# VectorE's order in an attention layer: a low part moved between the two maxima of the next score fill

**Profiler page.** One profiled execution on the slowest core, in us unless ns is written; L12 is line 12 of the kernel. 1 busy time (PEld: TensorE's weight loads), 2 busy tenths in 40 slices (PEclk: granted clock), 3 DMA queues, 4 the chain that ended last, 5 costly groups with the idle time before them and its releaser, 6 DMA issues. The chain is left out here.

```text
span 2180.1 us, 36321 instructions
## 1 busy us (share of the span) xinstructions
PE 1987.2 (91%) x13216; PEld 1481.4 (68%) x13216; DVE 1422.9 (65%) x3112; ACT 1181.1 (54%) x2127; POOL 348.8 (16%) x444
## 2 busy tenths in 40 slices
PE   8899978999999999999987799989999998859996
PEld 6788847888888888888864345455454444446775
DVE  1567645767677676767664466676676766537886
ACT  0344436868687777768642245555555555612321
POOL 1222201000000000000013012031040120014554
PEclk9899989999999999999996579989989979869998
DMA  4301120000000000000023221322222323111110
GB/s 150 96 11 68 40 77 14 11 1 20 1 21 11 11 20 1 11 1 11 1 71 69 47 47 31 51 38 67 39 39 44 53 50 75 40 58 31 57 44 25
DMA packets 69694, 84.47 MB, mean 39 GB/s; under 512 B 15416, under 2 KB 60304, under 8 KB 69264
## 3 DMA queue, kind: packets, MB, share of 16 engines
q1 hardware_dynamic: 68192, 81.23, 15.1%
q10 hardware_dynamic: 1328, 0.92, 0.2%
HBM read 39.91 MB, written 16.78 MB: 26 GB/s over the span
## 5 line engine op out<-in xcount | busy, mean ns | idle before, releaser
L1958 DVE TENSOR_REDUCE soft_mx<-soft_bank 128x1 f32<-128x512 f32 (+3 forms) x640 | 377.7, 632 | 159.2 <-PE soft_bank L1662 105.2
L1836 ACT ACTIVATE soft_pT<-soft_psS 128x1024 f32<-128x1024 f32 (+3 forms) x384 | 296.9, 809 | 169.3 <-PE soft_psS L1693 115.9
L1082 DVE TENSOR_TENSOR attn_pT<-attn_ring,attn_pT 128x512 fp32r<-128x512 f32 (+1 forms) x320 | 218.5, 683 | 134.3 <-ACT attn_pT L1003 134.2
L1003 ACT ACTIVATE attn_pT<-attn_ring 128x512 fp32r<-128x512 f32 (+1 forms) x320 | 194.3, 607 | 136.3 <-PE attn_ring L951 69.2
L1060 DVE TENSOR_REDUCE attn_nmax<-attn_psS 128x1 f32<-128x616 f32 x256 | 203.5, 796 | 56.0 <-PE attn_psS L83 54.3
L1652 PE MATMUL soft_bank<-keep_ks,soft_qs 48*128 48x512 f32 (+3 forms) x768 | 170.2, 463 | 54.5 <-DVE soft_mx L1958 52.5
L1652 PEld LDWEIGHTS soft_bank<-keep_ks,soft_qs 48*128 48x128 f32 x768 | 78.4, 205 | 190.1 <-DVE soft_mx L1958 126.0
L993 ACT ACTIVATE soon_prob<-soon_prob,attn_rinv 128x616 f32<-128x616 f32 x256 | 203.8, 831 | 0.0
L984 ACT ACTIVATE soon_prob<-attn_psS,attn_nmax 128x616 f32<-128x616 f32 x256 | 200.3, 787 | 5.5 <-DVE attn_nmax L1060 5.1
L951 PE MATMUL attn_ring<-share_ident,soon_prob 128*128 128x128 f32 (+1 forms) x1280 | 191.2, 272 | 1.0 <-DVE attn_pT L1082 0.6
L1707 PE MATMUL soft_psO<-soft_pT,soon_prob 128*32 128x512 f32 (+3 forms) x1536 | 181.4, 547 | 1.9 <-ACT soft_pT L1836 1.9
(11 more groups left out here) (324 smaller groups left out, 4238.9 us busy)
## 6 DMA issues: line engine op xcount, KB each, us to landing
soft_qs<-pass_qk SPq DMA_DIRECT2D x180, 64.0 KB, 2.4
keep_ks<-pass_qk SPq DMA_DIRECT2D x180, 64.0 KB, 2.4
x_layer<-attn_xn SPq DMA_DIRECT2D x12, 512.0 KB, 2.9
fold_x_all<-in_x SPq DMA_DIRECT2D x4, 1024.0 KB, 13.1
keep_xT<-in_xT SPq DMA_DIRECT2D x4, 1024.0 KB, 6.7
out<-moe_acc SPq DMA_DIRECT2D x16, 256.0 KB, 2.2
share_xs<-x_layer SPq DMA_DIRECT2D x3, 1024.0 KB, 5.9
share_xs<-x_layer SPq DMA_DIRECT2D x6, 512.0 KB, 3.8
```

The costliest lines, as they stand in the source:

```text
L1003: nc.scalar.activation(pT[0][0:rows, g % PT_RING, :], ring[at["p", u, j] % RING][0:rows, :], ACT.Copy).then_inc(p_hi, 1)
L1082: nc.vector.tensor_tensor(pT[1][0:rows, g % PT_RING, :], ring[at["p", u, j] % RING][0:rows, :], pT[0][0:rows, g % PT_RING, :].bitcast(F32) ...
L1836: nc.scalar.activation(pT[:, (2 * u + z) % 4, :, 0:wd], psS[z][:, :, 0:wd], ACT.Exp, scale=SCALE3).then_inc(exp_done, 1)
L1958: nc.vector.tensor_reduce(heads, bank[at[name] % RING3][:, 0:len(zs) * wd].rearrange("p (z w) -> p z w", w=wd), X, ALU.max).then_inc(dve_r ...
```

**Old kernel.**

| | before |
|---|---|
| median of 3 runs | 2182.86 us |
| the profiled execution | 2181.89 us, its span 2180.1 us |
| TensorE matmul busy | 1987.2 us (91%) |
| VectorE busy | 1422.9 us (65%) |
| ScalarE busy | 1181.1 us (54%) |
| maxima, L1958 | 640 instructions, 377.7 us busy, 1172.9 to 1869.6 us of the span |

**Task.**

```python
q_in = _apply_rope(x.reshape(B, S, H, D), sin, cos).reshape(B, S, E)   # S = 1024, H = 16, D = 16
q = (q_in @ Wq.T + bq).reshape(B, S, H, D)
k = (q_in @ Wk.T + bk).reshape(B, S, H, D)
v = (x @ Wv.T + bv).reshape(B, S, H, D)
scores = jnp.einsum('bqhd,bkhd->bhqk', q, k) * scale          # causal mask
attn = jax.nn.softmax(scores, axis=-1)
attn_out = jnp.einsum('bhqk,bkhd->bqhd', attn, v).reshape(B, S, E) @ out_proj_w.T + out_proj_b
x1 = _layer_norm(x + attn_out, ln1_w, ln1_b)                  # then experts and a second norm
```

**Patch.** VectorE gets an order of its own. A low part (`x`, `r`, `qk`, `ct`) is held back when the next item in the list that takes a bank or is otherwise VectorE's is a fill of a phase after the first; that fill's first half is reduced, then the low part is made, then the second half is reduced. The other engines keep their order, and `by_dve` counts along VectorE's own. What is computed stays the same.

```diff
+LOWS3 = ("x", "r", "qk", "ct")
+TAKES3 = LOWS3 + ("v", "mt", "rt", "y", "fill")
+
+
+def vector_order3(order):
+
+    out, held = [], None
+    for i, name in enumerate(order):
+        if name[0] in LOWS3:
+            taken = next((z for z in order[i + 1:] if z[0] in TAKES3 + ("mf", "ln", "we", "wg", "rot")), ("",))
+            if taken[0] == "fill" and taken[1] > 0:
+                held = name
+                continue
+        if name[0] == "fill":
+            out.append((*name, 0))
+            if held:
+                out.append(held)
+                held = None
+            out.append((*name, 1))
+        else:
+            out.append(name)
+    return out
...
+            vector_order = vector_order3(order)
...
-                by_act[name], by_dve[name] = acts, dves
+                by_act[name] = acts
+            for name in vector_order:
+                dves += name[0] in ("x", "r", "qk", "rt", "ct", "y", "fill")
+                by_dve[name] = dves
...
-                    def maxima(G, n):
+                    def maxima(G, n, p):
                         t, c, wd, zs = FILLS[n]
-                        for p in range(2):
-                            name = ("fill", G, n, p)
-                            dve.wait_ge(slot_ps, at[name] + 1)
...
+                        name = ("fill", G, n, p)
+                        dve.wait_ge(slot_ps, at[name] + 1)
...
-                    for what, *which in order:
+                    for what, *which in vector_order:
```

More of the change, by code:

```diff
@@ L1950, in qk_low @@
                                                        in1=qk[0][:, m, cols].bitcast(F32), op0=ALU.add, op1=ALU.subtract).then_inc(dve_read, 1)
-                    def maxima(G, n):
+                    def maxima(G, n, p):
                         t, c, wd, zs = FILLS[n]
-                        for p in range(2):
-                            name = ("fill", G, n, p)
-                            dve.wait_ge(slot_ps, at[name] + 1)
-                            heads = mx[:, G % 2, t, c, :].rearrange("p (z two) -> p two z", two=2)[:, p, zs[0]:zs[-1] + 1]
-                            nc.vector.tensor_reduce(heads, bank[at[name] % RING3][:, 0:len(zs) * wd].rearrange("p (z w) -> p z w", w=wd),
-                                                    X, ALU.max).then_inc(dve_read, 1)
+                        name = ("fill", G, n, p)
+                        dve.wait_ge(slot_ps, at[name] + 1)
+                        heads = mx[:, G % 2, t, c, :].rearrange("p (z two) -> p two z", two=2)[:, p, zs[0]:zs[-1] + 1]
+                        nc.vector.tensor_reduce(heads, bank[at[name] % RING3][:, 0:len(zs) * wd].rearrange("p (z w) -> p z w", w=wd),
+                                                X, ALU.max).then_inc(dve_read, 1)
                     def both_chunks(G, _):
```

**Effect.** Slower: a run takes 0.97% more time than it did.

| | before | after |
|---|---|---|
| median | 2182.68 us (4 runs, 2180.25 to 2186.82) | 2203.76 us (4 runs, 2200.32 to 2210.28) |
| ratio | | 1.0097, 95% interval 1.0077 to 1.0116 |
| the profiled execution, its span | 2181.89 us, 2180.1 us | 2210.28 us, 2208.5 us |
| TensorE matmul busy | 1987.2 us | 2000.2 us |
| VectorE busy | 1422.9 us | 1423.2 us |

The account below looks back on a forecast made before the run. TensorE was taken to bound the kernel where the change acts. Losses near 10 us less gains of 3 to 4 us gave +6 us, lowered to +4 as TensorE has other work between some items: 2187 us, range 2179 to 2193.

Parts of the forecast that it names:

- The step that a transpose's bank is freed too late: Transposes of the second rotated part, straight behind the fill: their bank's low part ends later, TensorE stands about 1.5 us per batch.
- the low parts of x that had hidden a fill's matmuls: Low parts of x, two per batch: without them ahead of the maximum, VectorE idles some 0.6 us each.
- all losses: Per batch 1.5 + 3 x 0.6 us, about 3.3 us; over three batches near 10 us on.
- The step that the q and k projections give 3 to 4 us back: At q and k projections an earlier maximum gains about 0.25 us each, perhaps fifteen times: 3 to 4 us off.
- the other end of the prediction: 24 projections of each batch give back 0.4 us each, losses hide behind scores and weighted sums: 2174 us; chance of faster 0.19.
- the prediction's own sum: Whole kernel: near 10 us on and 3 to 4 us off, +6 us, lowered a little to +4.

**Why the prediction was wrong.**

The direction was right, the size wasn't: the forecast was 4 us up, in a range that ended at 2193 us, and the change costs 21 us (2203.8 against 2182.7 us).

The change works in the attention of the third layer, which runs in 16 phases; the numbers by phase are of phases 1 to 11, where nearly all of the loss gathers. A low part is what VectorE computes from a bank of PSUM before the bank is free; it is now made one maximum (the reduction of one bank of scores) later.

**The main cause has two parts of like size: TensorE stands behind low parts that come late, and its matmuls run slower because its clock is lower.** In the two profiled executions phases 1 to 11 took 473.1 us before and 500.8 us after, 27.7 us more. With the same matmuls TensorE was idle 12.6 us more and busy 15.1 us more, at a mean granted clock of 0.92 in place of 0.95 (84 us of these phases at half clock in place of 43). On the medians the change costs 21 us; if the idle time is the same in every execution, some 12.6 us of it are stands and the other 8 or 9 us, by subtraction, the clock.

**The stands come where a single item takes the low part's bank.** Where the next item in the bank is a single one (a transpose, a projection, a transpose of maxima or context), it waits for the low part alone, and that comes later by a whole maximum. With only the 22 such low parts moved, TensorE was idle 8.5 us more and the kernel took 2197.8 us against 2181.7 us. With only the other 20, whose bank the next fill (matmuls of scores into two banks) takes, TensorE was idle 3.0 us more and the kernel took 2181.6 against 2181.1 us, in a wide interval that reaches 10 us of cost. More than half of the stands are six transposes of a rotated part, up to 1.4 us each, 6.7 us in all.

**The step that a transpose's bank is freed too late held.** The prediction read 1.5 us of standing at one place in each batch, and 1.37, 1.11 and 1.11 us came there. A second place in each batch was not foreseen (the first rotated part of the second half, three stands of 1.04 us), and the low parts of x that had hidden a fill's matmuls cost 0.3 to 0.55 us each, a little less than the 0.6 forecast. The prediction put all losses at near 10 us; the idle time grew by 12.6 us. So this term was near in size too.

**The step that the q and k projections give 3 to 4 us back failed.** There VectorE's waits for ScalarE's copy did vanish, 39.6 us in 25 waits down to 6.9 us in 4. But the maximum that starts earlier frees a bank that nobody waits for alone. Where a fill comes next it takes both banks and starts when the later of the two is read; where a transpose comes next it wants the low part's bank, and stood 1.44 us in place of 1.20 us. With only the 21 low parts of the projections moved, TensorE's idle time was 0.4 us more, not 4 us less, and the kernel took 2190.9 us against 2181.1 us. This also refutes the other end of the prediction, a strong gain at the projections and 2174 us. Without this gain the prediction's own sum, 10 us on, would have come to 2193 us, the end of its range; the rest is the clock.

**The term that was missing is TensorE's clock.** The sum held only waits, with every matmul at the time that it took before. In the phase that projects q and k for the second batch the mean granted clock was 1.00 before and 0.90 after, and TensorE was busy 45.1 us in place of 40.1 us with the same matmuls: part of it ran at 1.2 GHz, half clock, where before it ran at 2.4 GHz. One stretch of 6.8 us at half clock, where the kernel before had the full one behind the same work, was measured to cost 2.5 us. The Trainium skill, TensorE: Matmul & The Clock Gate (Terms), puts the penalty at the throttled time times one minus the ratio, an estimate of 3.4 us by its rule; the trace agrees in kind and has less, 2.5 us. The profile of before showed that the clock moves; its row of the granted clock, the span in 40 slices in tenths, goes between 9 and 8 again and again and down to 5 where the third layer's attention begins:

```profile
PEclk9899989999999999999996579989989979869998
```

The Trainium skill, TensorE: Matmul & The Clock Gate, section "A second HAM failure mode: psum-queue depth-cycling", tells of a TensorE that idles briefly but often between groups while it cycles through PSUM banks, and whose clock then swings between the two levels. This kernel has both, a ring of three banks with short waits and a clock that goes to half and back in every batch; that the one brings the other is shown by no run here.

**The half clock doesn't follow the stands.** With the 12 low parts of x and of the context moved, the profiled execution had 5.0 us more idle time and only 0.9 us of slower matmuls; with the 21 of the projections moved it had 0.4 and 13.4 us. With one stand in an earlier phase and nothing else changed, an execution that was 0.6 us behind that of before when phase 1 began, the kernel took 2189.7 us against 2181.7 us, at a median clock of 0.9295 against 0.934. A stretch at half clock appeared in phase 3, behind 15.5 us of work that was the same as before, busy time and all. Making TensorE stand for about 1 us at three places, with VectorE's order left alone, cost 12.0 us (2194.3 against 2182.3 us), as moving three low parts to the same effect did (2193.8 against 2181.1 us); both hold 3 us of stands.

Of the nine changed kernels eight have a lower median clock than before, 0.9275 to 0.931 against 0.9325 to 0.934, stands or not; the ninth, with the 20 low parts moved whose bank a fill takes, has 0.9355. That looks as if the kernel before sat at a favourable position that almost any change gives up, but no run shows it. How much of the clock part the stands bring, and how much any disturbance would, stays open.

**What to carry to other kernels.**

When an engine's order is changed to fill a wait, ask of each moved release who takes that buffer next, and whether that item needs it alone or together with another: the second kind hardly minds the order of the two, the first pays the full delay. A wait that vanishes from the profile is worth nothing if the engine that bounds the kernel wasn't behind it; price it by that engine's waits, not by those of the engine that is reordered. To part stands from slower matmuls, compare TensorE's busy and idle time over a stretch with the same matmuls in both traces. Where TensorE's clock moves between its levels in the profile, widen the range on the slow side for any change, and compare times only with the mean clock beside them: a kernel's own runs can span more than the effect.

**What the runs showed of the hardware.**

- One kernel, that with 20 moved low parts, took 2175.1 us at a mean granted clock of 0.940 and 2198.6 us at 0.926, 23 us apart with the same instructions. The 51 runs of the kernel before that were run alongside the experiments lie between 2177.7 and 2191.0 us, at 0.936 to 0.928.
- Three added stands of about 1 us each, at three places, cost 12 us, and three elsewhere that left only 0.6 us each cost 12.5 us on the median; the latter's ten runs fell into two groups, four from 2181.9 to 2186.3 us and six from 2193.2 us up.
- With one stand added long before, the granted clock fell to half behind a stretch in which TensorE was busy 14.12 of 15.50 us; in the kernel before it did not, and the busy time there was the same. The stretch began 0.3 us later in the first. What went before it in those 15.5 us doesn't tell the two apart.
